# Shifted attention: PSUM banks moved from weighted sums to maxima, and an earlier transpose

## What was changed

In shifted calls the weighted sums have one PSUM bank instead of two, and the maxima have three instead of two. The banks of maxima are given out by the number of the top within its quad, with the turn as number TURN. A product of a new quad now waits until the sums of the quad before have been transposed, and VectorE transposes them behind the first maximum of its quad instead of behind the fourth.

```diff
-        o_ps = [sc.ps(f"o{i}", [P, S]) for i in range(2)]
+        o_ps = [sc.ps(f"o{i}", [P, S]) for i in range(1 if shifted else 2)]
...
-            m_ps = [sc.ps(f"m{i}", [P, S]) for i in range(2)]
+            m_ps = [sc.ps(f"m{i}", [P, S]) for i in range(3)]
...
-        M_AHEAD = 2
+        M_AHEAD = 3
...
+        def bank_of(n):
+            return m_ps[n % 3]
+
+        def bank_read(i, n):
+            before = n - 3 if n >= 3 else max(k for k in range(TURN + 1) if k % 3 == n % 3) - (TURN + 1)
+            return M_AHEAD + use(i, before) + 1
...
                 def maximum(b, g, n):       # TensorE
-                    pe.wait_ge(m_read, M_AHEAD + use(i, n) - 2 + 1)
-                    m = m_ps[use(g, n) % 2]
+                    pe.wait_ge(m_read, bank_read(i, n))
+                    m = bank_of(n)
...
                 def turn(b, g):
                     pe.wait_ge(m_read, M_AHEAD + use(i, TURN))
-                    pe.transpose(m_ps[use(g, TURN) % 2][0:4 * NT, 0:P],
+                    pe.transpose(bank_of(TURN)[0:4 * NT, 0:P],
...
                 def product(b, g, kb):
                     if kb == 0:
-                        pe.wait_ge(NM.sem, NM.at(i - 2, "tok"))
+                        pe.wait_ge(NM.sem, NM.at(i - len(o_ps), "tok"))
...
-                        mm = pe.matmul(o_ps[g % 2][32 * j:32 * j + ONES, lo:S], vq[g % 2][:, kb, j, :],
+                        mm = pe.matmul(o_ps[g % len(o_ps)][32 * j:32 * j + ONES, lo:S], vq[g % 2][:, kb, j, :],
...
                 def quad(b, g, ahead):      # VectorE
-                    steps = {3: to_tokens, 5: invert, 6: divide}
+                    steps = {0 if shifted else 3: to_tokens, 5: invert, 6: divide}
```

More of the change, by code:

```diff
@@ L681, in maximum @@
                     dve.wait_ge(m_done, M_AHEAD + use(i, n) + 1)
-                    m = m_ps[use(g, n) % 2][:, 0:len(heads) * keys]
+                    m = bank_of(n)[:, 0:len(heads) * keys]
                     if len(heads) == 2:
@@ L694, in turned @@
                     dve.wait_ge(sh[g % 2], 32 * (AHEAD + 2 * b + g // 2))
-                    dve.tensor_copy(topt[g % 2][:, :], m_ps[use(g, TURN) % 2][0:4 * NT, 0:P]).then_inc(m_read, 1)
+                    dve.tensor_copy(topt[g % 2][:, :], bank_of(TURN)[0:4 * NT, 0:P]).then_inc(m_read, 1)
                 def to_tokens(b, g):
@@ L702, in to_tokens @@
                     dve.wait_ge(NM.sem, NM.at(i, "tok") - 1)
-                    dve.transpose(tok[:, :, :].rearrange("p a m -> p (a m)"), o_ps[g % 2][:, :]).then_inc(*NM("tok"))
+                    dve.transpose(tok[:, :, :].rearrange("p a m -> p (a m)"), o_ps[g % len(o_ps)][:, :]).then_inc(*NM("tok"))
                 def invert(b, g):
```

## The program it belongs to

```python
# Hopfield block, two steps (STEPS = 2, BETA = 1)
state = q
for _ in range(STEPS):
    sim = jnp.einsum('bqhd,bkhd->bqhk', state, k)
    att = jax.nn.softmax(BETA * sim, axis=-1)
    state = jnp.einsum('bqhk,bkhd->bqhd', att, v)
...
# causal block
scores = jnp.einsum('bhqd,bhkd->bhqk', q, k) / jnp.sqrt(jnp.float32(HD))
scores = jnp.where(causal, scores, -jnp.inf)
attn = jax.nn.softmax(scores, axis=-1)
y = jnp.einsum('bhqk,bhkd->bhqd', attn, v)
```

## Where the time went without the edit

| | |
|---|---|
| time before, median of 3 runs | 3282.21 us (3279.61 to 3295.57) |
| the profiled execution | 3294.96 us, span 3293.2 us, granted clock 0.795 |
| PE / DVE / ACT / POOL busy, whole span | 67% / 69% / 39% / 27% |
| 512 to 925 us (h, shifted) | 413.00 us: PE 346.21, DVE 339.04, ACT 247.12 us busy, granted clock 1.00 |
| 1071 to 1431 us (first causal attention) | 360.00 us: PE 338.83, DVE 262.81, ACT 175.08 us busy, granted clock 0.98 |
| 2668 to 3034 us (second causal attention) | 366.00 us: PE 346.11, DVE 261.20, ACT 176.75 us busy, granted clock 0.93 |
| from one turn to the next, causal | 10.55 us (1204.85 to 1215.40 us) |
| from one turn to the next, h | 13.20 us (827.40 to 840.60 us) |

### One profiled run, no edit

How to read it: one execution, slowest core, us unless ns; L and a number is a source line. 1 busy time by engine, 2 the same in 40 slices (tenths; PEclk the granted TensorE clock), 3 DMA queues, 4 the chain that set the end, 5 groups by cost and what they waited for, 6 DMA issues and landing times. The chain is left out here.

```text
span 3293.2 us, 47183 instructions
## 1 busy us (share of the span) xinstructions
PE 2207.4 (67%) x11440; PEld 792.4 (24%) x11440; DVE 2268.9 (69%) x3653; ACT 1284.4 (39%) x1683; POOL 886.7 (27%) x1111
## 2 busy tenths in 40 slices
PE   3398868888864999972405666655657569998522
PEld 1121122222122333331301111111113223333312
DVE  6512237888866677757457999999974837776672
ACT  6579915555542355520013222222212315555000
POOL 2100000000022233320124666666630303333102
PEclk7699968999976999965656666677769759999556
DMA  4322201111123111110120000000000411111203
GB/s 137 95 59 65 60 20 29 33 38 34 32 59 105 36 42 43 43 65 24 38 56 0 1 0 0 0 0 0 0 0 0 123 50 40 44 45 31 80 0 93
DMA packets 131969, 133.28 MB, mean 40 GB/s; under 512 B 18240, under 2 KB 120768, under 8 KB 131648
## 3 DMA queue, kind: packets, MB, share of 16 engines
q1 hardware_dynamic: 130624, 129.88, 13.5%
q0 software_dynamic: 1280, 2.62, 0.3%
HBM read 68.73 MB, written 57.02 MB: 38 GB/s over the span
## 5 line engine op out<-in xcount | busy, mean ns | idle before, releaser
L558 ACT ACTIVATE h_pr<-h_s 128x1024 f32<-128x1024 f32 x512 | 492.4, 1023 | 283.0 <-PE h_s L604 279.5
L687 DVE TENSOR_REDUCE layer_attn_top<-layer_attn_m 128x1 f32<-128x384 f32 (+3 forms) x768 | 452.3, 594 | 170.9 <-PE layer_attn_m L583 156.2
L558 ACT ACTIVATE layer_attn_pr<-layer_attn_s 128x1024 f32<-128x1024 f32 (+3 forms) x512 | 348.4, 703 | 347.9 <-PE layer_attn_s L604 345.2
L1931 POOL TENSOR_TENSOR all_v<-ss_st,ss_c_sb 128x512 f32<-128x512 f32 x256 | 401.3, 1574 | 235.9 <-DVE ss_st L1868 235.9
L1868 DVE TENSOR_TENSOR_SCAN ss_st<-ss_decay,ss_bu 128x512 f32<-128x512 f32 x256 | 444.1, 1735 | 0.0
L687 DVE TENSOR_REDUCE h_top<-h_m 128x1 f32<-128x512 f32 x512 | 325.4, 679 | 87.3 <-PE h_m L579 86.7
L542 POOL TENSOR_SCALAR_AFFINE_SELECT layer_attn_pr<-layer_attn_pr 128x256 f32<-128x256 f32 x512 | 208.0, 407 | 518.5 <-ACT layer_attn_pr L558 516.7
L579 PE MATMUL layer_attn_m<-layer_attn_ks,layer_attn_qs 64*128 64x128 bf16 (+3 forms) x1024 | 274.7, 309 | 50.2 <-DMA layer_attn_ks<-stack_k 50.2
L1636 PE MATMUL ss_u<-ss_stack,ss_spread 96*128 96x512 bf16 x256 | 126.4, 503 | 230.0 <-DVE ss_bu L1860 229.1
L616 PE MATMUL h_o<-h_pr,h_vq 128*32 128x512 f32 x2048 | 273.6, 606 | 0.9 <-ACT h_pr L558 0.9
L604 PE MATMUL h_s<-h_qs,h_ks 64*128 64x512 bf16 x1024 | 253.7, 386 | 29.3 <-ACT h_pr L558 21.1
(11 more groups left out here) (332 smaller groups left out, 3143.8 us busy)
## 6 DMA issues: line engine op xcount, KB each, us to landing
layer_attn_qs<-stack_q SPq DMA_DIRECT2D x128, 98.0 KB
h_ks<-stack_k SPq DMA_DIRECT2D x128, 96.0 KB
stack_q<-layer_prep_q_part SPq DMA_DIRECT2D x96, 128.0 KB, 2.3
stack_k<-layer_prep_k_part SPq DMA_DIRECT2D x96, 128.0 KB, 2.3
layer_attn_ks<-stack_k SPq DMA_DIRECT2D x128, 96.0 KB
expert_planes<-layer_experts_in_zeros SPq DMA_DIRECT2D x16, 512.0 KB, 2.9
h_qs<-stack_q SPq DMA_DIRECT2D x64, 98.0 KB
stack_q<-hp_q_part SPq DMA_DIRECT2D x48, 128.0 KB, 2.3
```

The lines of the kernel that those rows point to most:

```text
L558: act.activation(pr[n % 4][:, :, 0:S - lo], s_ps[n % 2][:, :, 0:S - lo], ACT.Exp, scale=scale)\
L687: dve.tensor_reduce(to, m, AX.X, ALU.max, negate=True).then_inc(m_read, 1)
L1931: pool.tensor_tensor(hc[j % HC], st[j % RING][:, :], c_sb[f][:, :], ALU.mult)\
```

## On the chip

Run time went up by 10.8%.

The changed kernel takes 3638.78 us (median of 3 runs, 3636.70 to 3660.74) where the kernel before took 3282.21 us: a ratio of 1.108, 95% interval 1.101 to 1.116. It is 357 us slower; the forecast was 3342 us, 60 us slower.

The account below looks back on a forecast made before the run. The prediction took TensorE to bound the causal stages: 3282 us plus 67 us for their new waits, minus 7 us gained in the second Hopfield pass, gives 3342 us, range 3285 to 3385.

Parts of the forecast that it names:

- TensorE sets the pace in the causal stages, and a third bank frees nothing there: Two causal stages: maxima's weights are booked waiting 0.84 us for VectorE, but the product streams meanwhile, so no gain.
- The rival: Causal stages: booked waits are real; third bank wins 0.85 us a quad, about 3208 us; faster by over 0.5%: chance 0.13.
- The first maximum waits for the cast, the product for the transpose, 1.15 us a causal quad: Top of each causal quad: cast, first maximum, reduce and transpose delay the product from 1206.09 to 1207.23, about 1.15 us.
- The sum: 67 us for the causal stages: Two causal stages: about 1.15 us a quad over some 29 quads in each makes 67 us more.
- the chain: Causal quads: product waits through cast, first maximum, reduce and tokens' transpose, about 1.15 us a quad on full TensorE.
- The Hopfield pass gains 7 us: Second Hopfield pass: third bank hides a product's length from VectorE, TensorE stands about 1 us longer; net gain 7 us.

## Looking back

### Why the prediction was wrong

The main cause of the slowdown is TensorE's clock. In the two causal stages the granted clock fell from 0.98 and 0.93 to 0.52 and 0.59, and these stages grew by 207.9 and 153.1 us, all but 5 us of the 366 us between the two profiled executions. When TensorE's new waits were filled with matmuls that nobody reads, with every wait kept, the clock went back to 0.95 and 0.93 and the kernel from 3639 to 3338 us. So about 300 of the 357 us are the clock's; some 50 are left to the waits themselves and to the unread matmuls.

Point by point:

- *TensorE sets the pace in the causal stages, and a third bank frees nothing there.* Right, by what the kernel with the filled waits shows: in 250 us at the full clock its weight loads of the maxima were still booked as waiting 45.4 us for VectorE, in some 22 quads of 11.48 us, 2.1 us a quad, against 2.0 us before with two banks. The maximum behind a product starts at 1302.53 us, as that product ends (1301.53 + 1.07 us), just as it did before: the booked waits go with the product, not with a bank that is missing. The rival, that these waits were real and the third bank would remove them, for 3208 us, falls with it.
- *The first maximum waits for the cast, the product for the transpose, 1.15 us a causal quad.* Right in mechanism, and nearly in size at the full clock: 11.48 us a quad with the waits filled against 10.55 us before, 0.93 us. The two stages together grew by 65 us in that kernel (38.6 and 26.6 us). That this comes so near the 67 us of the forecast is in part chance: the first stage of that kernel ran its first 41 us at a clock of 0.50, the kernel before ran the same stretch at 0.95, and the 65 us also hold what the unread matmuls cost.
- *The sum: 67 us for the causal stages.* This is the step that failed. Each row was taken at the full clock, and the waits were added as if the rest of the quad would keep its length; a loss of the clock was put at nothing, without a reason. The rest of the quad did not keep its length: in the changed kernel the causal stages grew by 361 us. At a turn that started at the full clock TensorE waited 0.52, 0.37 and 0.54 us, and right behind it the clock halved; the first product took 1.93 us instead of 1.06 us, and a whole quad some 30 us later 17.24 us instead of 10.55 us. The direction that was forecast, slower, came from the chain, which is there; most of the loss has a cause that the forecast did not hold.
- *The Hopfield pass gains 7 us.* It lost 4.8 us, with its clock at 0.85 instead of 0.94. With the waits filled, at 0.93, it gained 9.5 us. Here too the term was sized for a clock that the change took away. The third bank does help there: with the single bank for sums and its earlier transpose alone, the pass lost 46.6 us.

That a few tenths suffice was shown from both sides. The kernel before with only the first maximum waiting for the cast took 3646 us, as much as the whole change; with only the single bank for sums and its earlier transpose it took 3560 us; the changed kernel without the wait for the cast took 3577 us. The kernel before stood near an edge. At most tops of its causal quads TensorE waited once, 0.52 us, and the clock held. Behind three turns of the first causal stage that waited 0.77 or 0.78 us it fell, and came back each time: behind the turn at 1192.92 us the clock was 0.50 from 1194.5 to 1197.5 us and 1.00 from 1198 us (another wait of 0.77 us, at 1365.54 us, did not lose it). In the changed kernel it stayed low: 0.50 from 1290 to 1630 us in the first causal stage, and in the second it came back only for short stretches (1.00 from 3040 to 3048 us, 0.50 from 3050 to 3130 us).

The Trainium skill has this pattern in "TensorE: Matmul & The Clock Gate", section "A second HAM failure mode: psum-queue depth-cycling": short idles between groups of matmuls, as a kernel goes round its PSUM banks, can send the clock back and forth between its levels. The traces agree with the cause, as none of the three waits behind which the changed kernel lost its clock was longer than 0.54 us, and in the Hopfield pass with the back and forth (0.50 from 738 to 741 us, 1.00 from 741.5 to 751 us, 0.50 from 751.5 to 754.5 us). In the first causal stage the measurement is worse than that: the clock stayed at 0.50 from 1290 to 1630 us.

What stays open is what exactly the clock answers to. With the same five unread matmuls moved to the middle of the quad, and the waits at its top left open, the clock was 0.73 and 0.82 in the causal stages and the kernel took 3585 us, so neither the gaps alone nor the amount of work alone explains every run. The unread matmuls also have 128 rows where the kernel's own maxima have 64, and no run parts their form from their amount.

### What to carry to other kernels

When a change adds even a few tenths of a microsecond of waiting to a TensorE that runs at the full clock without much to spare, price the sum twice: once at the clock of the trace, and once with the stage at the lower level (here 17.24 against 10.55 us a quad). Give the lower one a chance of its own; how large it should be, these runs do not show. Short falls of the clock in the trace of before are a sign to look for: here there were three in the first causal stage. And when banks are shared out anew, look at which wait the new sharing puts on the first instruction behind a hand-over between engines; if a wait there can't be avoided, unread matmuls in it can pay for themselves, as they did here by 300 us; the kernel with them was still 1.3% slower than the kernel before.

### What the runs showed of the hardware that was not expected

A busy TensorE did not get its clock back. Between 1300 and 1400 us both kernels below are in the first causal stage, and TensorE is busy to nearly the same share: the changed kernel (windows: stretch, length, busy time and counts of PE, PEld, DVE, ACT and POOL, granted clock, DMA share, GB/s)

```profile
1300.00:1400.00 100.00, 94.32 (x452) 23.18 (x444) 49.40 (x95) 31.87 (x47) 20.61 (x53) 0.50 0.09 27
```

and the one with its waits filled by unread matmuls

```profile
1300.00:1400.00 100.00, 95.15 (x719) 32.91 (x717) 70.35 (x142) 46.90 (x70) 30.45 (x78) 1.00 0.15 41
```

are busy for 94 and 95 us of 100, one at 0.50 and one at 1.00. Matmuls at half the clock last longer and fill the time (a product took 1.93 us instead of 1.06 us), so the busy share hides the loss, and the column with the granted clock is the one that tells it. Nor did the clock at which a stage begins save it: the changed kernel went through the first maxima of its first causal stage at 0.50 and of its second at 0.97 (2880 to 2904 us), yet in the second the clock had fallen to a mean of 0.52 in the next 24 us.
